# Pairwise distances formed inside the mixture-of-heads steps, one batch behind, in place of a stage of their own

### What is the reference?

```python
x = x + jnp.tanh(g_xattn[0]) * _L0_xattn_ref(_layernorm(x, axis=-1), ctx_1024, ctx_1024)
x = x + jnp.tanh(g_ffn[0]) * _L0_ffn_ref(_layernorm(x, axis=-1), L0_ffn_w_q, ...)
x = x + jnp.tanh(g_xattn[1]) * _L1_xattn_ref(ctx_1024, _layernorm(x, axis=-1))
...
        def _pairwise_euclidean(a, b):
            aa = jnp.sum(a * a, axis=-1)[:, None]
            bb = jnp.sum(b * b, axis=-1)[None, :]
            ab = a @ b.T
            return jnp.sqrt(jnp.maximum(aa + bb - 2.0 * ab, 0.0))
...
            D = _pairwise_euclidean(small, large)
            R = _dtw_cost(D)
```

### What was edited?

The class `Distances` holds what the distance stage had, without its loads of x: it reads the residual sum `xo` while it is still in the chip. Its work for batch b-1 stands inside step b of the mixture of heads. The PSUM bank of the queries serves the transposes and both products. The last batch has a step of its own at the end. The context is loaded in the step of its own batch, behind the store of x. The loads of the later weights move to ScalarE's queue in the warp stage, and the key biases from VectorE to GpSimd there.

```diff
@@ -157,6 +157,19 @@
         step(i * 2 + 1, 1)
     step(B - 2, 0)
     step(B - 1, 1, front=False)
+def in_lagging_phases(engine, step):
+    step(-1, 1, main=False, behind=False)
+    step(0, 0, behind=False)
+    step(1, 1)
+    with engine.Fori(0, (B - 4) // 2) as i:
+        step(i * 2 + 2, 0)
+        step(i * 2 + 3, 1)
+    step(B - 2, 0)
+    step(B - 1, 1, front=False)
+    step(B, 0, front=False, main=False)
 class Kernel:
@@ -521,7 +534,102 @@
+class Distances:
+    TINY = 1.0e-30
+    def __init__(self, k, ctx, xo, xo_ready, bank, dist):
+        nc = k.nc
+        sb = lambda n, s: ctx.enter_context(nc.sbuf_tensor(f"dist_{n}", s, F32))
+        sem = lambda n: k.semaphore(ctx, f"dist_{n}")
+        self.k, self.xo, self.xo_ready, self.dist = k, xo, xo_ready, dist
+        self.c, self.cT = [sb(f"c{u}", [128, D]) for u in range(2)], [sb(f"cT{u}", [128, DT, S]) for u in range(2)]
+        self.ln = LayerNorm(k, ctx, "dist_ln")
+        self.ones = sb("ones", [128, 128])
+        self.yT, self.y2T = sb("yT", [128, DT, S]), sb("y2T", [128, DT, S])
+        self.csq, self.aa = sb("csq", [128, D]), sb("aa", [128, 2])
+        self.norms, self.raw, self.d2, self.root, self.floor, self.safe, self.quot = (
+            sb(n, [128, S]) for n in ("norms", "raw", "d2", "root", "floor", "safe", "quot"))
+        self.d = [sb(f"d{u}", [128, S]) for u in range(2)]
+        self.table_pull = sb("table_pull", [128, 1])
+        self.t_at, self.ab_at, self.bb_at = bank[:, 0:D], bank[:, D:D + S], bank[:, D + S:D + 2 * S]
+        self.c_loaded, self.d_stored = ([sem(f"{n}{u}") for u in range(2)] for n in ("c_loaded", "d_stored"))
+        self.ones_set, self.yT_ps, self.yT_ready, self.aa_ready, self.products, self.square, self.root_ready = map(sem, (
+            "ones_set", "yT_ps", "yT_ready", "aa_ready", "products", "square", "root_ready"))
+        self.newton, self.d_ready, self.table_in = map(sem, ("newton", "d_ready", "table_in"))
+    def load(self, sp, n, v):
+        sp.wait_ge(self.products, after(n - 1))
+        sp.dma_start(self.c[v][:, :], self.k.ins["ctx_1024"][n]).then_inc(self.c_loaded[v], 16)
+        sp.dma_start(self.cT[v][:, :, :], self.k.ins["ctxT_pairs"][n, 0].rearrange("(t p) s -> p t s", p=128)).then_inc(self.c_loaded[v], 16)
+    def store(self, sp, n, v):
+        sp.wait_ge(self.d_ready, after(n + 1))
+        sp.dma_start(self.dist[n], self.d[v][:, :]).then_inc(self.d_stored[v], 16)
+    def statistics(self, dve, n, v):
+        dve.wait_ge(self.xo_ready, after(n + 1))
+        self.ln.statistics(dve, n, self.xo[v][:, :])
+    def normalize(self, dve, n, v):
+        dve.wait_ge(self.yT_ps, after(n))
+        self.ln.normalize(dve, n, self.xo[v][:, :])
+    def transpose(self, pe, n):
+        pe.wait_ge(self.ln.xn_ready, after(n + 1))
+        for t in range(DT):
+            last = pe.transpose(self.t_at[:, 128 * t:128 * t + 128], self.ln.xn[:, 128 * t:128 * t + 128], self.k.ident[:, :])
+        last.then_inc(self.yT_ps, 1)
+    def copy_transposed(self, act, n, v):
+        act.wait_ge(self.c_loaded[v], loads(n, v, 2))
+        act.wait_ge(self.square, after(n * 3))
+        act.wait_ge(self.aa_ready, after(n))
+        act.activation(self.csq[:, :], self.c[v][:, :], ACT.Square, accum_out=self.aa[:, v:v + 1]).then_inc(self.aa_ready, 1)
+        act.wait_ge(self.yT_ps, after(n + 1))
+        act.wait_ge(self.products, after(n))
+        act.activation(self.yT[:, :, :], self.t_at.rearrange("p (t s) -> p t s", s=S), ACT.Copy)
+        act.activation(self.y2T[:, :, :], self.t_at.rearrange("p (t s) -> p t s", s=S), ACT.Square).then_inc(self.yT_ready, 1)
+    def multiply(self, pe, n, v):
+        pe.wait_ge(self.c_loaded[v], loads(n, v, 2))
+        pe.wait_ge(self.yT_ready, after(n + 1))
+        for t in range(DT):
+            pe.matmul(self.ab_at, self.cT[v][:, t, :], self.yT[:, t, :], start=(t == 0), stop=(t == DT - 1))
+        for t in range(DT):
+            last = pe.matmul(self.bb_at, self.ones[:, :], self.y2T[:, t, :], start=(t == 0), stop=(t == DT - 1))
+        last.then_inc(self.products, 1)
+    def squares(self, dve, n, v):
+        dve.wait_ge(self.products, after(n + 1))
+        dve.wait_ge(self.aa_ready, after(n + 1))
+        dve.tensor_scalar(self.norms[:, :], self.bb_at, self.aa[:, v:v + 1], None, ALU.add).then_inc(self.square, 1)
+        dve.wait_ge(self.square, after(n * 3 + 1))
+        dve.scalar_tensor_tensor(self.raw[:, :], self.ab_at, -2.0, self.norms[:, :], ALU.mult, ALU.add).then_inc(self.square, 1)
+        dve.wait_ge(self.square, after(n * 3 + 2))
+        dve.wait_ge(self.d_ready, after(n))
+        dve.tensor_scalar(self.d2[:, :], self.raw[:, :], 0.0, None, ALU.max).then_inc(self.square, 1)
+    def take_root(self, act, n):
+        act.wait_ge(self.square, after(n * 3 + 3))
+        act.wait_ge(self.d_ready, after(n))
+        act.activation(self.root[:, :], self.d2[:, :], ACT.Sqrt).then_inc(self.root_ready, 1)
+        act.wait_ge(self.table_in, after(n))
+        act.activation(self.table_pull[:, :], self.k.eps[:, :], ACT.Exp).then_inc(self.table_in, 1)
+    def newton_step(self, dve, n, v):
+        dve.wait_ge(self.root_ready, after(n + 1))
+        dve.tensor_scalar(self.floor[:, :], self.root[:, :], self.TINY, None, ALU.max).then_inc(self.newton, 1)
+        dve.wait_ge(self.newton, after(n * 3 + 1))
+        dve.reciprocal(self.safe[:, :], self.floor[:, :]).then_inc(self.newton, 1)
+        dve.wait_ge(self.newton, after(n * 3 + 2))
+        dve.tensor_tensor(self.quot[:, :], self.d2[:, :], self.safe[:, :], ALU.mult).then_inc(self.newton, 1)
+        dve.wait_ge(self.newton, after(n * 3 + 3))
+        dve.wait_ge(self.d_stored[v], stores(n, v))
+        dve.tensor_tensor(self.d[v][:, :], self.quot[:, :], self.root[:, :], ALU.add).then_inc(self.d_ready, 1)
+def stage_switch_attention(k, x_in, x_out, weights, chosen, dist):
@@ -578,6 +686,7 @@
             "o_done", "scale_step", "og_ready", "ogT_ps", "ogT_hi_ready", "ogT_lo_ready"))
         chosen_stored, mask_loaded = sem("chosen_stored"), sem("mask_loaded")
         oe_ready, out_done, xo_ready = map(sem, ("oe_ready", "out_done", "xo_ready"))
+        distances = Distances(k, ctx, xo, xo_ready, q_ps, dist)
@@ -600,23 +709,26 @@
+                def step(b, u, front=True, main=True, behind=True):
+                    nu = 1 - u
+                    if front:
+                        store_chosen(b + 1, nu)
+                    if main:
+                        store(b, u)
+                        if not isinstance(b, int) or b + 2 < B:
+                            load(b + 2, u)
+                        distances.load(sp, b, u)
+                    if front:
+                        load_masks(b + 1, nu)
+                    if behind:
+                        distances.store(sp, b - 1, nu)
                 load(0, 0)
...
+                in_lagging_phases(sp, step)
...
@@ -624,11 +736,18 @@
-                with pool.Fori(0, B) as b:
...
+                pool.memset(distances.ones[:, :], 1.0).then_inc(distances.ones_set, 1)
+                def step(b, u, front=True, main=True, behind=True):
+                    if behind:
+                        distances.ln.inverse_root(pool, b - 1)
+                    if front:
+                        ln.inverse_root(pool, b + 1)
+                        pool.wait_ge(xT_ready, after(b + 2))
+                        pool.wait_ge(y_done, after(b * 8 + 8))
+                        pool.tensor_tensor(xnT_lo[:, :, :], xnT[:, :, :], xnT_hi[:, :, :].bitcast(F32), ALU.subtract).then_inc(xT_lo_ready, 1)
+                in_lagging_phases(pool, step)
@@ -664,12 +783,18 @@
...
-                def step(b, u, front=True, main=True):
+                def step(b, u, front=True, main=True, behind=True):
                     nu = 1 - u
                     if not main:
-                        statistics(b + 1, nu)
-                        normalize(b + 1, nu)
-                        choose_experts(b + 1)
+                        if front:
+                            statistics(b + 1, nu)
+                            normalize(b + 1, nu)
+                            choose_experts(b + 1)
+                        if behind:
+                            distances.statistics(dve, b - 1, nu)
+                            distances.normalize(dve, b - 1, nu)
+                            distances.squares(dve, b - 1, nu)
+                            distances.newton_step(dve, b - 1, nu)
                         return
@@ -691,6 +816,10 @@
                         dve.memset(pace[:, :], 0.0)
                         dve.copy_predicated(v_sel[:, :, :], onehot[:, e, :].bitcast(I32).unsqueeze(2).to_broadcast([128, MH, MD]),
                                             y_ps[e % 2][:, :, :].rearrange("p m (h k) -> p (m h) k", k=MD)).then_inc(y_taken, 1)
+                        if e == 1 and behind:
+                            distances.statistics(dve, b - 1, nu)
```

(119 more changed lines are left out.)

### Where does the old version spend its time?

One profiled execution on the slowest core, in us unless ns is written; L12 is line 12 of the kernel. 1 busy time (PEld: TensorE's weight loads), 2 busy tenths in 40 slices (PEclk: granted clock), 3 DMA queues, 4 the chain that ended last, 5 costly groups with the idle time before them and its releaser, 6 DMA issues. The chain is left out here.

```text
span 1818.6 us, 32252 instructions
## 1 busy us (share of the span) xinstructions
PE 1414.3 (78%) x9741; PEld 1185.7 (65%) x9741; DVE 1210.1 (67%) x3015; ACT 594.0 (33%) x1724; POOL 368.3 (20%) x523
## 2 busy tenths in 40 slices
PE   3658999999999984580533578888689899789998
PEld 2337888888888874470521156666578688678887
DVE  5985777777777764699596848877645456455554
ACT  2331221211212112240210146666523477433332
POOL 4760000000000001100002524444323111122221
PEclk9779999999999995595765569999989899999999
DMA  5651211211112115354526258877422222200000
GB/s 185 186 155 25 59 30 33 54 30 42 45 30 52 36 27 145 100 160 57 125 71 178 92 141 189 189 186 182 114 64 70 68 87 79 61 12 21 19 17 18
DMA packets 194667, 156.14 MB, mean 86 GB/s; under 512 B 18806, under 2 KB 184519, under 8 KB 192296
## 3 DMA queue, kind: packets, MB, share of 16 engines
q1 hardware_dynamic: 163636, 125.26, 27.3%
q10 hardware_dynamic: 30964, 30.08, 5.6%
HBM read 108.47 MB, written 45.76 MB: 85 GB/s over the span
## 5 line engine op out<-in xcount | busy, mean ns | idle before, releaser
L725 DVE TENSOR_TENSOR moa_oe<-moa_mask,moa_ogT 128x1024 fp32r<-128x1024 bf16 x128 | 155.4, 1225 | 36.3 <-PE moa_k_ps L93 33.1
L91 PE MATMUL moa_k_ps<-moa_w_out_hi,moa_oe 128*128 128x256 f32 x512 | 150.2, 293 | 13.6 <-DVE moa_oe L725 13.6
L92 PE MATMUL moa_k_ps<-moa_w_out_lo,moa_oe 128*128 128x256 f32 x512 | 144.1, 281 | 0.0
L93 PE MATMUL moa_k_ps<-moa_w_out_hi,moa_oe 128*128 128x256 f32 x512 | 143.8, 281 | 0.0
L2014 PE MATMUL L_b_ps<-L_v,L_pT 128*128 128x128 f32 x1024 | 126.7, 281 | 1.2 <-issue 1.2
L2014 PEld LDWEIGHTS L_b_ps<-L_v,L_pT 128*128 128x128 f32 x1024 | 120.3, 195 | 6.8 <-issue 6.6
L91 PEld LDWEIGHTS moa_k_ps<-moa_w_out_hi,moa_oe 128*128 128x128 f32 x512 | 97.2, 190 | 22.5 <-issue 16.8
L1671 POOL TENSOR_TENSOR L_att<-L_masked,L_mask_add 128x512 f32<-128x512 f32 x64 | 81.4, 1271 | 141.5 <-DVE L_masked L1743 141.5
L692 DVE COPY_PREDICATED moa_v_sel<-moa_onehot,moa_y_ps 128x512 f32<-128x512 int32 x112 | 82.3, 735 | 33.3 <-DVE moa_v_sel L692 29.3
L1073 PE MATMUL proj_kv_ps<-proj_cT,L_wk 128*128 128x128 f32 x256 | 37.8, 296 | 84.5 <-PEq L1152 64.5
L91 PE MATMUL moa_y_ps<-moa_w_value_hi,moa_xnT_hi 128*128 128x512 f32 x256 | 102.1, 399 | 0.0
(11 more groups left out here) (341 smaller groups left out, 3821.4 us busy)
## 6 DMA issues: line engine op xcount, KB each, us to landing
bounce<-L_rel SPq DMA_DIRECT2D x64, 258.0 KB, 4.6
moa_mask<-chosen SPq DMA_DIRECT2D x32, 512.0 KB, 5.9
L_shifted<-bounce SPq DMA_DIRECT2D x64, 256.0 KB, 4.3
L_values<-proj_v ACTq DMA_DIRECT2D x32, 136.0 KB, 2.1
L_v<-L_values SPq DMA_DIRECT2D x32, 136.0 KB, 2.8
ret_staged_values<-in_w_value_dram ACTq DMA_DIRECT2D x8, 512.0 KB, 3.6
ret_staged_outputs<-in_w_out_dram ACTq DMA_DIRECT2D x8, 512.0 KB, 3.9
ret_cT<-in_ctxT_pairs_dram SPq DMA_DIRECT2D x16, 256.0 KB, 2.9
```

The lines of the kernel that those rows point to most:

```text
L91: pe.matmul(out, x_hi, w_hi, start=first, stop=False)
L92: pe.matmul(out, x_hi, w_lo, start=False, stop=False)
L93: return pe.matmul(out, x_lo, w_hi, start=False, stop=last)
L725: dve.tensor_tensor(oe[e % 2][:, :, :, :].rearrange("p a m s -> p a (m s)"), mask[:, e, :, :].rearrange("p m s -> p (m s)").unsqueeze(1).t ...
```

### What were the times without the change?

| what | value |
|---|---|
| median of 3 runs | 1827.85 us (1824.96 to 1829.48) |
| span of the profiled execution | 1818.6 us |
| TensorE busy | 1414.3 us (78%) |
| VectorE busy | 1210.1 us (67%) |
| ScalarE busy | 594.0 us (33%) |
| 212 to 672 us (mixture of heads): TensorE, VectorE, ScalarE busy | 435.79, 321.52, 94.12 of 460 us; granted clock 1.00 |
| 704 to 768 us (distances): TensorE, VectorE, ScalarE busy | 39.46, 47.08, 22.11 of 64 us; granted clock 0.50 |

### What was expected?

The prediction took the mixture's steps as bound by TensorE and VectorE in turn, and the distance stage as nearly serial. 1828 - 70 (saving) + 10 (ride) + 1 (shared DMA) = 1769 us, range 1759 to 1782 us.

### Faster or slower?

Run time went down by 3.4%.

The changed kernel takes 1766.47 us (median of 4 runs, 1761.98 to 1768.17) against 1826.40 us for the kernel before in the same measurement. The ratio is 0.9664, with a 95% interval of 0.9646 to 0.9682: about 60 us less. The forecast was 1769 us.

The account below looks back on a forecast made before the run.

Parts of the forecast that it names:

- the ride: Distance work of fifteen batches inside the mixture's steps: charged 0.65 us per step, 10 us in all.
- nearly serial time: From the mixture's last store to the warp's first load: 81.4 us, nearly all the distance stage with its start.
- The stretch that goes: Between the mixture's last store and the warp's first load: 70 us gross saving, about 11.5 us of 81.4 staying.
- the loads in their new place: Weight loads and biases moved to the warp: off VectorE's path, but for perhaps 1 us of shared DMA.
- The transposes in TensorE's busy stretch: Two transposes added to TensorE's busy stretch in each mixture step: 0.25 us per step.
- The products in the wait for the transposed x: Four products on TensorE, about 0.5 us, fit into its 0.75 us wait in each mixture step.
- The squares ahead of the choice of experts: Three VectorE operations, about 0.8 us against 0.33 and 0.20 us idle: some 0.4 us reach the masked product.
- The Newton step: On VectorE in each mixture step: 1.9 us falls into 1.78 us of idle before the residual sum.
- The way to a slower kernel: ScalarE's early copies with late context, or two table switches, hold every step 5 us: 1833 us; slower chance 0.02.
- the last batch's own chain: After the mixture's last store, statistics through store and stage change, with nothing to hide behind: about 11.5 us.

Follow-up runs that it names:

- all four experiments: Against the changed kernel: distance arithmetic left out, 0.9581; squares later, 0.9628; transposes three times, 1763.07 us. Against the kernel before: weight loads moved alone, 0.9946.

### Why was the prediction right?

**The main cause.** As a stage of its own the distances cost 3.57 us per batch. Inside the mixture's steps they cost 0.48 us, since nearly all of their work falls into waits that were there: VectorE's busy time grew by about 3.1 us per step (from 280.2 of 398 us to 318.2 of 405 us), the step by 0.48 us. Fifteen batches of sixteen made that move. The stretch between the mixture's last store and the warp's first load shrank from 81.4 to 12.2 us. Of these 69.2 us, 53.5 are the fifteen batches. The other 16 are the stage's start: its first finished distances came 25.1 us after the mixture's last store, and the last batch's now come 9.2 us after it. The last store itself moved back by 8.2 us. The warp's first row came 61.0 us earlier, and the kernel took 1766.5 in place of 1826.4 us. With all distance arithmetic left out the step went back to 33.64 us, that of before, and the ratio from 0.9664 to 0.9581. That prices the ride of all sixteen, the last one's own chain included, at 15 us; the traces show 13.8 us of it, 6.3 between the first and the last store and 7.5 behind it.

**What the stage's pace was.** The prediction took the stage as nearly serial time. What set it was VectorE: in 55 us of the stage it was busy 44.5 us and waited 7.1 us for the loads of x, while ScalarE waited 34.6 us and TensorE 12.1 us for it. TensorE ran there at a granted clock of 0.50, and the four products took 1.84 us in place of 0.91 us in the mixture at 1.00; but VectorE waited only 1.1 us for them, so the lower clock seems to explain little of the 3.57 us. No run tested it alone.

**The stretch that goes.** It was forecast that 70 us would go, with 11.5 us left for the last batch, which has nothing to hide behind. Measured: 69.2 us gone, 12.2 us left. What the forecast did not say is that the stage's start was long for a reason of its own. ScalarE issued 21 weight loads one after the other, until 703.2 us, before it took up the first batch, whose transposes had been ready since 695.9 us. With those loads moved to the warp alone, and the distance stage kept, the kernel took 9.8 us less (ratio 0.9946). So 9 of the 69 us needed no riding at all. For the loads in their new place 1 us was charged, and they cost none: from the warp's first load to its first row it is 4.1 us in both traces, and its 127 rows take 96.0 us in both.

**The transposes in TensorE's busy stretch.** Forecast 0.25 us per step, from eight transposes in 1.04 us. Measured 0.22 us: with four more transposes in the same place the step grew by 0.44 us, 0.11 us each, which is also what each adds to TensorE's time, and the two of the change are taken to cost the same. TensorE had been busy 379.2 of 398 us there.

**The products in the wait for the transposed x.** Forecast as free inside TensorE's wait of 0.75 us, and they are: from the mixture's transposes to the gate product it is 1.13 us in both traces.

**The squares ahead of the choice of experts.** It was forecast that 0.8 us on VectorE against 0.33 and 0.20 us of idle time leaves 0.4 us. This is the term that was too large: by those very numbers it is 0.27 us. Measured were 0.26 us on VectorE's timeline, and 0.23 us of step when the three operations were moved behind the scaled output. The ride was charged 10 us in all, and the last store came 8.2 us later: 6.2 us are 0.48 us in each of 13 steps, 0.7 us the last two intervals, 0.9 us the time up to the first store, and 0.5 us arose before the mixture's first load and is none of the change's. The prediction also gave the step before as 33.2 us, where the mean is 33.64 us; nothing in its sum hangs on that.

**The Newton step.** It was forecast that 1.9 us fit into 1.78 us of idle time. They do: its four operations take 1.86 us, from the start of the last masked product to the residual sum it is 3.01 us in both traces, and the next step's first work waits 0.5 to 0.6 us for TensorE as before.

**The way to a slower kernel.** It was that ScalarE's new place ahead of the probabilities' copy, a late context, or two table switches per step would hold every step by 5 us. In the steps none showed. The context had landed when ScalarE came to it. The copies of the transposed x end at 635.1 us, and the probabilities' copy starts at 639.0 us. Only in the last batch's own chain was the context late. Its transposes ended at 698.2 us, and ScalarE, which squares the context first, was free to copy them at 699.1 us:

```profile
697.78 0.44 PE L581 MATMUL moa_q_ps<-ident,dist_ln_xn 128*128 128x128 f32 x2 [2.68 <-DVE dist_ln_xn L242]
```

```profile
698.72 0.42 ACT L588 ACTIVATE dist_csq<-dist_c 128x256 f32<-128x256 f32 x1 [16.90 <-DMA dist_cT<-in_ctxT_pairs_dram]
```

This accounts for 0.9 us of the 12.2, and the forecast for them was 0.7 us too low. The two table loads of each step take 1.28 us each, inside a pause of over 10 us. "ScalarE: Activation LUTs" of the Trainium skill, section "What ACT_TABLE_LOAD costs", gives about 1283 ns for the load and about 1380 ns of drain besides, for every switch. The trace agrees with the first: 1.28 us. It does not show the second: the load starts 0.02 us after the end of the operation before it, and the root 0.01 us after the load.

### What carries over to other kernels?

A short stage of dependent small operations can be paced by one engine, while a longer stage beside it leaves waits on that same engine. Here VectorE paced it, and the distances cost 3.57 us per batch alone and 0.48 us inside a step of the stage before. Lay each piece of the short stage against a named wait of its engine in the larger step. Here what fitted was free (the products, the Newton step), and what exceeded the waits ahead of the next link cost the excess (the squares, 0.23 us). Look also at the start of the stage that is to go: if an in-order queue first issues loads for later, a move of those issues alone brings part of the gain (9 us here).

### What did the runs show of the hardware beyond expectation?

Some issues of small bias loads on ScalarE's queue took 2.2 to 3.3 us; most others took 0.5 us. Large loads stood before them, and the warp stage was loading its distances at the same time. The same loads show issues of 2.0 to 4.4 us in the traces of all four experiments, and of the bias loads none above 0.98 us in the trace of before, where they stood at the head of the distance stage. What holds them is not shown. The timeline of ScalarE in the changed kernel:

```profile
712.08 0.49 ACTq L1492 DMA_DIRECT2D L_bk<-in_L_xattn_bk_dram  x1
712.60 2.21 ACTq L1494 DMA_DIRECT2D L_bp<-in_L_xattn_bp_dram  x1
714.83 2.23 ACTq L1495 DMA_DIRECT2D L_rw<-in_L_xattn_r_w_bias_dram  x1
717.09 3.31 ACTq L1496 DMA_DIRECT2D L_rr<-in_L_xattn_r_r_bias_dram  x1
```

The kernel before took 1826.4 us (1824.49 to 1829.48) in one session and 1818.5 us (1816.34 to 1820.17) in another. And unchanged code, from the path scan to the end of the second attention layer, took between 621.7 and 634.5 us in six profiled executions. A gain of this size is therefore read from ratios within one measurement and from intervals within the touched stretch, not from the spans of two profiles.
